# Startup tiles of a fused attention and mixture-of-experts kernel: a software pipeline whose last four steps stand inside the first attention body

## The chip, the cores and the metric

The kernel runs on one core of a Trainium2 chip. The metric is its device time in microseconds. A core has TensorE (matmuls; PE in the profile, PEld its weight loads), VectorE (DVE), ScalarE (ACT), GpSimd (POOL), and SyncE (SP), whose queue issues all the transfers here. Each engine works through a list of its own in order, and engines wait for each other at semaphores.

## The reference

For x of shape (4, 1024, 256), float32:

```
mod = (silu(c) @ wmod).reshape(4, 6, 1, 256)        # sa, ca, ga, sb, cb, gb
ga, gb = sign(g) * max(|g|, 0.25)
h = layernorm(x) * (1 + ca) + sa
qkv = h @ qkv_w.T + qkv_b                           # 16 heads of 16
q, k = rotate(q), rotate(k); q, k = q/|q|, k/|k|    # rotary, then unit length
attn = softmax(q k^T * 16**-0.5) v
x = x + ga * (attn @ out_w.T + out_b)
h = layernorm(x) * (1 + cb) + sb
x = x + gb * sparse_mixer_top2_of_8_experts(h)
```

## The kernel before

Attention comes first, then the experts; the change touches attention alone. The 4096 rows are 32 tiles of 128, eight to a batch (`TPB`). A tile goes through these stages:

- `ln`: statistics on VectorE (`bn_stats` and the five small operations of `variance`), the inverse root on GpSimd (`rsA`), the normalised tile `xnA` on VectorE.
- `proj`: TensorE transposes `xnA` (L678), `hTA` is scaled and shifted with `modT`, TensorE projects V (L686, four records) and Q and K together (L704), and VectorE adds the biases into `V` and `qk`.
- `rope`: four elementwise operations make `rc`; square, row sum `ss`, inverse norm `inv`; VectorE scales `rc` (L469), then splits it into a high and a low float16 part in `QK` (L480, L482; `a_split`).
- `turn`: four groups of matmuls with the identity turn `QK` over into a PSUM bank, and ScalarE copies each into `KT` or `QT` (L292, `t_copy`).

A body is one pair of four heads and half the queries of a batch; there are 32. It has 16 exponentials of 128x1024 (L327), two to each of its eight groups m, with the score matmuls ahead (L630) and the value matmuls behind (L658). `beside(w, m)` puts other tiles' stages between them. Body b carries `ln` of tile b+10, `proj` of b+9, `rope` of b+8 and `turn` of b+7. Every engine's list is the loop `for w in ALL`, in which the bodies -10 to -1 have no attention: they are the prologue, and in each the stages of a body run one after the other (the `not w.main` branches). There ScalarE takes the scaling of `hTA`, the square and a square root, and VectorE the rope (`turned_rows`) and a reciprocal. In a body with attention VectorE scales `hTA`, and GpSimd does the rope, the square and `inv` as a power of -0.5 (L371).

The order at the start: SyncE issues all loads. `wm` holds the modulation matrix, in the memory of the exponentials `EX`; `mod`, `gaB`, `wo` and `ob` lie there too. After silu TensorE computes `modT` for the first layer norm, and then the rows of all six modulation vectors (L605). VectorE makes the gates of them (`mod_rows`), they go to memory and come back spread over the partitions, and right ahead of body 0 `gates` multiplies the output projection and its bias by the gate (12 products). All engines wait for it (`setup` 5) ahead of body 0. From body 8 on the attention output of finished tiles is projected (`add`), normed (`norm`) and stored, beside the other work.

The two PSUM banks `psM` are shared by the stages beside attention: `bank(i, ...)` makes a matmul wait until the last content was read.

Of the kernel before, what the change touches and what calls it, by code (L numbers as in the profile page):

```python
# [7 lines left out]
ALU = mybir.AluOpType  # L8
# [21 lines left out]
PIECE = 256  # L30
LN_EPS = 1e-5
# [36 lines left out]
def attention(nc, x, qkv_wT, qkv_b, out_wT, out_b, cT, wmod, gate_w, ident, ident16, rope, mod_dram, x1_dram, h2_dram, LG):  # L68
    with ExitStack() as ctx:
# [30 lines left out]
        rc = sb("rc", [P, 2 * H, HD])  # L100
        rs_ = sb("rs_", [P, 2 * H, HD])
# [29 lines left out]
        gaB = EX[:, 3, :].rearrange("p (b d) -> p b d", b=B)  # L131
        late = EX[:, 4:7, :].rearrange("p a n -> p (a n)")
        mod = late[0:B, 0:6 * D]
        sgn = late[0:B, 6 * D:8 * D].rearrange("p (s d) -> p s d", s=2)
        wo = late[:, 8 * D:10 * D].rearrange("p (k d) -> p k d", k=KD)
        ob = late[:, 10 * D:11 * D]
# [8 lines left out]
        s_modw = sem("s_modw")  # L145
        s_modb = sem("s_modb")
        setup = sem("setup")
        silu_exp = sem("silu_exp")
# [58 lines left out]
        class Body:  # L207


            def __init__(self, b):  # L210
                def tile(t, n=NT):
                    return t if 0 <= t < n else None
                self.b = b
                self.main = 0 <= b < BODIES
                self.ln = tile(b + TPB + 2)
                self.proj = tile(b + TPB + 1)
                self.rope = tile(b + TPB)
                self.turn = tile(b + TPB - 1)
                self.out = tile(b - 1, BODIES)
                self.add = tile(b - TPB)  # L220
                self.norm = tile(b - TPB - 1)

        ALL = [Body(b) for b in range(-TPB - 2, BODIES + TPB + 1)]
# [11 lines left out]
        def mod_bank(n):  # L235
            return psO[n][0:B, :] if n < 2 else psS[1][0:B, 0, :]
# [4 lines left out]
        def _(sp):  # L241
            sp.dma_start(ct[:], cT.rearrange("(k p) b -> p k b", p=P)).then_inc(s_modw, 16)
            for u in range(2):
                sp.dma_start(xA[:, u, :], x_v[:, u, :]).then_inc(s_xA[u], 16)
            sp.dma_start(wm[:], wmod.rearrange("(k p) n -> p k n", p=P)).then_inc(s_modw, 16)
            sp.dma_start(wqkv[:], qkv_wT.rearrange("(k p) n -> p k n", p=P)).then_inc(s_w, 16)
            sp.dma_start(wo, out_wT.rearrange("(k p) n -> p k n", p=P)).then_inc(s_w, 16)
            sp.dma_start(qkvb[:], qkv_b.rearrange("(a n) -> a n", a=1).to_broadcast([P, 3 * D])).then_inc(s_w, 16)
            sp.dma_start(ob, out_b.rearrange("(a n) -> a n", a=1).to_broadcast([P, D])).then_inc(s_w, 16)
            sp.dma_start(idn[:], ident).then_inc(s_w, 16)  # L250
            sp.dma_start(idn16[:], ident16).then_inc(s_w, 16)
            sp.dma_start(rp[:], rope).then_inc(s_w, 16)
            sp.dma_start(gw[:], gate_w.rearrange("(k p) e -> p k e", p=P)).then_inc(s_w, 16)

            sp.wait_ge(mod_ready, 6)
            sp.dma_start(mod_dram, mod).then_inc(s_modb, 16)
            sp.wait_ge(s_modb, 16)
            m6 = mod_dram.rearrange("(a b) (s d) -> a b s d", a=1, s=6)
            sp.dma_start(gaB, m6[:, :, GA, :].to_broadcast([P, B, D])).then_inc(s_modb, 16)
            sp.dma_start(modB[:], m6[:, :, SB:CB + 1, :].to_broadcast([P, B, 2, D])).then_inc(s_modb, 16)  # L260
            for u in range(2):
                sp.dma_start(xC[:, u, :], x_v[:, u, :]).then_inc(s_xC[u], 16)

            x1_v = x1_dram.rearrange("(g p) d -> p g d", p=P)
            h2_v = h2_dram.rearrange("(g p) d -> p g d", p=P)
            for w in ALL:
# [9 lines left out]
                if w.ln is not None and w.ln + 2 < NT:  # L276
                    sp.wait_ge(a_xn, w.ln + 1)
                    sp.dma_start(xA[:, w.ln % 2, :], x_v[:, w.ln + 2, :]).then_inc(s_xA[w.ln % 2], 16)
# [5 lines left out]
        def _(act):  # L284
            act.wait_ge(s_modw, 32)
# [7 lines left out]

            def body(w):
                if not w.main:
                    if w.proj is not None:
                        after(act, mod_t, 1)
                        act.wait_ge(a_hT_ps, w.proj + 1)
                        bat = w.proj // TPB
                        for k in range(KD):  # L300
                            ins = nc.scalar.activation(hTA[:, k, :], psM[0][:, k * P:(k + 1) * P], ACT.Identity,
                                                       bias=modT[:, 0, k, bat:bat + 1], scale=modT[:, 1, k, bat:bat + 1])
                        ins.then_inc(a_hT, 1)
                    if w.turn is not None:
                        turned(w.turn, 0)
                    if w.rope is not None:
                        act.wait_ge(a_rope, w.rope + 1)
                        nc.scalar.activation(rs_[:], rc[:], ACT.Square).then_inc(a_sq, 1)
                    if w.turn is not None:
                        turned(w.turn, 1)  # L310
                    if w.rope is not None:
                        act.wait_ge(a_ss, w.rope + 1)
                        nc.scalar.sqrt(ss[:], ss[:]).then_inc(a_root, 1)
                    if w.turn is not None:
                        turned(w.turn, 2)
                        turned(w.turn, 3)
                    return
                if w.b == 0:
                    act.wait_ge(setup, 5)
                for j in range(UNITS):  # L320
# [4 lines left out]
                    elif n >= EXN:  # L325
                        act.wait_ge(b_pv, done[(n - EXN) // 2])
                    nc.scalar.activation(EX[:, n % EXN, :], psS[n % 2][:].rearrange("p h q -> p (h q)"), ACT.Exp,  # L327
                                         scale=SCALE).then_inc(b_exp, 1)
                    if w.turn is not None and j in (3, 11, 13, 15):
                        turned(w.turn, (3, 11, 13, 15).index(j))  # L330
            for w in ALL:
                body(w)

        @block.gpsimd
        def _(pool):
# [7 lines left out]

            def body(w):
                if w.add is not None:
                    c = w.add
                    pool.wait_ge(s_xC[c % 2], 16 * (c // 2) + 16)
                    after(pool, c_x1, c)
                    nc.gpsimd.tensor_tensor(xg[:], xC[:, c % 2, :], gob[:, c // TPB, :], ALU.add).then_inc(c_xg, 1)
                if w.norm is not None:  # L350
                    d, v, bat = w.norm, w.norm % 2, w.norm // TPB
                    pool.wait_ge(c_xn, d + 1)
# [4 lines left out]
                if w.rope is not None and w.main:  # L357
                    t = w.rope
                    cos = rp[:, t % TPB:t % TPB + 1, 0, :].to_broadcast([P, 2 * H, HD])
                    sine = rp[:, t % TPB:t % TPB + 1, 1, :].to_broadcast([P, 2 * H, HD])  # L360
                    pool.wait_ge(a_qk, t + 1)
                    pool.wait_ge(a_split, 2 * t)
                    nc.gpsimd.tensor_tensor(rc[:], qk[:], cos, ALU.mult)
                    nc.gpsimd.tensor_tensor(rs_[:, :, 0::2], qk[:, :, 1::2], sine[:, :, 0::2], ALU.mult)
                    nc.gpsimd.tensor_tensor(rs_[:, :, 1::2], qk[:, :, 0::2], sine[:, :, 1::2], ALU.mult).then_inc(a_turn, 1)
                    pool.wait_ge(a_turn, t + 1)
                    nc.gpsimd.tensor_tensor(rc[:], rc[:], rs_[:], ALU.add).then_inc(a_rope, 1)
                    pool.wait_ge(a_rope, t + 1)
                    nc.gpsimd.tensor_tensor(rs_[:], rc[:], rc[:], ALU.mult).then_inc(a_sq, 1)
                    pool.wait_ge(a_ss, t + 1)  # L370
                    nc.gpsimd.tensor_tensor(inv[:], ss[:], mhalf[:], ALU.pow).then_inc(a_inv, 1)  # L371
# [14 lines left out]
                if w.ln is not None:  # L386
                    t = w.ln
                    pool.wait_ge(a_step, 4 * t + 4)
                    nc.gpsimd.tensor_tensor(veA[:], mvA[:, 1:2], eps[:], ALU.add).then_inc(a_pool, 1)
                    pool.wait_ge(a_pool, t + 1)  # L390
                    nc.gpsimd.tensor_tensor(rsA[:], veA[:], mhalf[:, 0:1], ALU.pow).then_inc(a_rstd, 1)
            for w in ALL:
                if w.b == 0:
                    pool.wait_ge(setup, 5)
                    pool.wait_ge(s_modb, 48)
# [3 lines left out]
        def _(dve):  # L399

            dve.wait_ge(silu_exp, 1)
            nc.vector.tensor_scalar(ce[:], ce[:], 1.0, None, ALU.add).then_inc(silu_done, 1)
            dve.wait_ge(silu_done, 1)
            nc.vector.reciprocal(ce[:], ce[:]).then_inc(silu_done, 1)
            dve.wait_ge(silu_done, 2)
            nc.vector.tensor_tensor(cs[:], ct[:], ce[:], ALU.mult).then_inc(silu_done, 1)

            dve.wait_ge(mod_ps, 1)
            nc.vector.tensor_copy(modT[:, 0, :, :], psS[0][:, 0, 0:KD * B].rearrange("p (k b) -> p k b", k=KD))
            nc.vector.tensor_scalar(modT[:, 1, :, :], psS[0][:, 0, KD * B:2 * KD * B].rearrange("p (k b) -> p k b", k=KD),  # L410
                                    1.0, None, ALU.add).then_inc(mod_t, 1)

            def mod_rows():

                dve.wait_ge(mod_ps, 2)
                for n in range(3):
# [3 lines left out]
                m6 = mod.rearrange("b (s d) -> b s d", s=6)  # L420
                nc.vector.tensor_scalar(sgn, m6[:, GA::3, :], 0.0, 2.0, ALU.is_ge, ALU.mult).then_inc(mod_ready, 1)
                nc.vector.tensor_scalar(m6[:, CA::3, :], m6[:, CA::3, :], 1.0, None, ALU.add)
# [3 lines left out]
                nc.vector.tensor_tensor(m6[:, GA::3, :], m6[:, GA::3, :], sgn, ALU.mult).then_inc(mod_ready, 1)  # L426
# [889 lines left out]
```

## Time and profile before

| | |
|---|---|
| median of 3 runs | 1592.85 us (1592.28 to 1595.9) |
| the profiled execution's own time | 1592.92 us |
| its span, first to last instruction | 1590.7 us |
| granted TensorE clock, mean | 0.919 |
| busy: TensorE, ScalarE, VectorE, GpSimd | 84%, 64%, 60%, 37% |

The profile is of one execution. Its span is compared with its own time to see what lies around it. Busy shares are means over prologue, bodies and experts, and each stretch has limits of its own; `PEclk` is the share of full clock that TensorE was granted.

### The profile page before, as it was taken

What the parts mean: (1) busy time and instruction counts of PE and PEld (TensorE: products, weight loads), DVE (VectorE), ACT (ScalarE), POOL (GpSimd) and SP (SyncE); (2) the same over time, 40 slices, a digit from 0 to 9 for tenths busy, and PEclk for the clock granted to TensorE, in tenths of its full rate; (3) what the DMA queues carried; (4) which work ended last, traced back from release to release, by engine and by line L of the source; (5) the groups of instructions that cost most, each with busy time, mean ns of one, the idle gap of its engine ahead of it and who ended that gap; (6) DMA issues with size and microseconds to landing.
All of it is one profiled execution on the core that took longest, in us unless ns stands there. A gap on an engine that the chain in (4) does not pass through costs nothing. (4 is left out here: it accounts for less than half of the span.)

```text
span 1590.7 us, 32059 instructions
## 1 busy us (share of the span) xinstructions
PE 1341.6 (84%) x12332; PEld 886.9 (56%) x12332; DVE 947.1 (60%) x1725; ACT 1019.5 (64%) x1227; POOL 589.9 (37%) x625
## 2 busy tenths in 40 slices
PE   4545999999999999999742499999999999999950
PEld 2222333344444444333421388888888888888840
DVE  3555444455555554222439677777777778777738
ACT  1224888888888888999201466666666666667622
POOL 0002555666677666111323322323222222323114
PEclk9677999999999999999755699999999999999985
DMA  4000000000000000000115366666756575667536
GB/s 145 11 10 7 8 8 8 15 25 28 28 28 28 28 20 23 21 25 28 44 57 197 141 229 229 223 238 210 252 199 242 208 253 205 241 221 233 171 110 227
DMA packets 108676, 183.79 MB, mean 116 GB/s; under 512 B 7716, under 2 KB 82468, under 8 KB 108584
## 3 DMA queue, kind: packets, MB, share of 16 engines
q1 hardware_dynamic: 101096, 162.06, 29.4%
q0 software_dynamic: 7488, 20.46, 4.0%
q8 instruction: 63, 1.03, 0.3%
q14 instruction: 29, 0.24, 0.1%
HBM read 159.66 MB, written 22.83 MB: 115 GB/s over the span
## 5 line engine op out<-in xcount | busy, mean ns | idle before, releaser
L327 ACT ACTIVATE EX<-psS 128x1024 f32<-128x1024 f32 x512 | 506.3, 1049 | 88.6 <-PE psS L630 78.7
L1261 PE MATMUL psG<-xh,wh 128*128 128x256 f16 x1248 | 340.9, 273 | 3.7 <-issue 2.3
L1261 PE MATMUL psG<-xh,wl 128*128 128x256 f16 x1248 | 340.8, 273 | 0.0
L1261 PE MATMUL psG<-xl,wh 128*128 128x256 f16 x1248 | 340.8, 273 | 0.0
L658 PE MATMUL psO<-EX,V 128*17 128x256 f32 x4096 | 271.5, 383 | 0.0
L1142 DVE SCALAR_TENSOR_TENSOR wl<-wf,wh 128x2048 f16<-128x2048 f32 x117 | 266.8, 2281 | 0.0
L630 PE MATMUL psS<-QT,KT 64*128 64x512 f16 x1024 | 198.0, 388 | 35.4 <-ACT EX L327 23.4
L934 ACT ACTIVATE wh<-wf 128x2048 f16<-128x2048 f32 x117 | 223.7, 1912 | 0.0
L955 ACT ACTIVATE sg<-psG 128x512 f32<-128x512 f32 x156 | 93.1, 597 | 175.2 <-PE psG L1261 175.2
L1245 PE MATMUL psY<-wh,hh 128*128 128x256 f16 x624 | 170.2, 273 | 3.0 <-issue 3.0
L1245 PE MATMUL psY<-wl,hh 128*128 128x256 f16 x624 | 170.1, 273 | 0.0
L1245 PE MATMUL psY<-wh,hl 128*128 128x256 f16 x624 | 170.1, 273 | 0.0
L996 POOL TENSOR_TENSOR gate<-cnt 128x1 f32<-128x1 f32 x39 | 9.5, 243 | 406.6 <-DVE come L1183 397.5
L630 PEld LDWEIGHTS psS<-QT,KT 64*128 64x128 f16 x1024 | 49.1, 93 | 199.4 <-ACT EX L327 101.3
L371 POOL TENSOR_TENSOR inv<-ss,mhalf 128x32 f32<-128x32 f32 x24 | 130.6, 5443 | 67.0 <-DVE ss L545 67.0
L1179 DVE TENSOR_TENSOR hl<-hf,hh 128x512 f16<-128x512 f32 x156 | 107.0, 686 | 81.4 <-ACT hh L967 81.4
L658 PEld LDWEIGHTS psO<-EX,V 128*17 128x17 f32 x4096 | 94.2, 97 | 108.9 <-issue 57.9
L1169 DVE SCALAR_TENSOR_TENSOR hf<-psG,sg 128x512 f32<-128x512 f32 x156 | 107.5, 689 | 65.8 <-ACT sg L955 65.8
L1261 PEld LDWEIGHTS psG<-xh,wh 128*128 128x128 f16 x1248 | 122.3, 98 | 18.2 <-issue 2.5
L1261 PEld LDWEIGHTS psG<-xl,wh 128*128 128x128 f16 x1248 | 122.4, 98 | 14.3
L1261 PEld LDWEIGHTS psG<-xh,wl 128*128 128x128 f16 x1248 | 122.4, 98 | 14.3
L967 ACT CAST hh<-hf 128x512 f16<-128x512 f32 x156 | 96.1, 616 | 34.4 <-DVE hf L1169 34.4
(189 smaller groups left out, 1868.7 us busy)
## 6 DMA issues: line engine op xcount, KB each, us to landing
wf<-w SPq DMA_DIRECT2D x117, 1024.0 KB, 8.2
wf<-ys_dram SPq DMA_DIRECT2D x16, 512.0 KB, 6.0
xA<-x SPq DMA_DIRECT2D x32, 128.0 KB, 2.1
xC<-x SPq DMA_DIRECT2D x32, 128.0 KB, 2.2
x_dram<-x SPq DMA_DIRECT2D x32, 128.0 KB, 1.7
h_dram<-h SPq DMA_DIRECT2D x32, 128.0 KB, 1.7
X<-x_dram SPq DMA_DIRECT2D x1, 4096.0 KB, 14.7
y<-X SPq DMA_DIRECT2D x8, 512.0 KB, 3.5
```

What stands on the lines that cost most here:

```text
L327: nc.scalar.activation(EX[:, n % EXN, :], psS[n % 2][:].rearrange("p h q -> p (h q)"), ACT.Exp, scale=SCALE).then_inc(b_exp, 1)
L371: nc.gpsimd.tensor_tensor(inv[:], ss[:], mhalf[:], ALU.pow).then_inc(a_inv, 1)
L630: mm = nc.tensor.matmul(psS[n % 2][:, hh, :], KT[rows, bat % 2, 2 * quad + p, kt * P:(kt + 1) * P], QT[rows, bat % 2, 2 * quad + p, c * HA ...
L658: mm = nc.tensor.matmul(psO[c][32 * h:32 * h + HV, q:q + PIECE], V[:, t % VRING, quad * QUAD + h, :], EX[:, (2 * g + h // 2) % EXN, h % 2 ...
L934: nc.scalar.activation(wh[:, u, n, :], wf[:, u, n, :], ACT.Copy, scale=WS).then_inc(down_hi if n == W2 else up_hi, 1)
L955: nc.scalar.activation(sg[:, p % 2, :, :], psG[p % 2][:, :, 0, :], ACT.Silu, scale=1.0 / WS).then_inc(m_sg, 1)
L967: nc.scalar.copy(hh[:, u, p * GU:(p + 1) * GU, :], hf[:, p % 2, :, :]).then_inc(m_hh, 1)
L1142: nc.vector.scalar_tensor_tensor(out=wl[:, u, n, :], in0=wf[:, u, n, :], scalar=WS, in1=wh[:, u, n, :], op0=ALU.mult, op1=ALU.subtract).th ...
L1169: nc.vector.scalar_tensor_tensor(out=hf[:, p % 2, :, :], in0=psG[p % 2][:, :, 1, :], scalar=1.0 / WS, in1=sg[:, p % 2, :, :], op0=ALU.mult ...
L1179: nc.vector.tensor_tensor(hl[:, u, p * GU:(p + 1) * GU, :], hf[:, p % 2, :, :], hh[:, u, p * GU:(p + 1) * GU, :], ALU.subtract).then_inc(m ...
L1245: mm = nc.tensor.matmul(psY[v][:, r, :], (hh, hl)[a][:, v, f, r * P:(r + 1) * P], (wh, wl)[b_][:, v, W2, f * D:(f + 1) * D], start=(f == 0 ...
L1261: mm = nc.tensor.matmul(psG[p % 2][:, g, n, :], (wh, wl)[a][:, u, n, k * F + f * P:k * F + (f + 1) * P], (xh, xl)[b][:, u, k, :], start=(k ...
```

## The change

The ten prologue bodies go. In their place stand 11 steps, `STEPS_A`, in which each stage works on another tile: step s takes `ln` of tile s+1, `proj` of s, `rope` of s-1, `norm` (square, inverse norm, scale, splits) of s-2 and `turn` of s-3. Steps 0 to 6 run by themselves; steps 7 to 10 are put between the exponentials of body 0 by `INSIDE`: step 7 over the groups 0 to 2, and steps 8, 9 and 10 whole into groups 3, 4 and 5. Body 0 carries no stages of its own any more.

- In the steps GpSimd does the rope, but for tiles 6 to 8 (`ROPE_DVE`), which VectorE does. ScalarE does the scaling of `hTA`, the square and, newly, the high part of the split. The inverse norm is ScalarE's root and VectorE's reciprocal for tiles 0 to 4 (`SQRT`), GpSimd's power from tile 5 on.
- The Q and K projection of a step uses PSUM bank 0, after V's; bank 1 is left to the turns. `rc` and `rs_` have two buffers.
- The modulation matrix is loaded in two parts. `modT` needs the first. The matmuls for the other four vectors come behind step 1 on TensorE, and `mod_rows`, which now also zeroes `psO`, ahead of step 2 on VectorE. `gaB`, `wo` and `ob` have memory of their own.
- `gates` moves to VectorE's list ahead of body 2. The first to wait for it are the output stages in body 8.
- The loads are issued in another order, and silu waits for its own small load alone.

The core of the diff:

```diff
+STARTS = TPB + 3
+SQRT = 5
+ROPE_DVE = (6, 7, 8)
+INSIDE = ((7, 0, 3), (7, 3, 5), (7, 5, 7), (8, 0, 7), (9, 0, 7), (10, 0, 7), (0, 0, 0), (0, 0, 0))
...
+                self.ln = tile(s + 1, TPB + 2)
+                self.proj = tile(s, TPB + 1)
+                self.rope = tile(s - 1, TPB)
+                self.norm = tile(s - 2, TPB)
+                self.turn = tile(s - 3, TPB - 1)
...
+            def start(w, i):
+
+                if i == 0 and w.proj is not None:
+                    if w.s == 0:
+                        act.wait_ge(mod_t, 1)
+                    act.wait_ge(a_hT_ps, w.proj + 1)
...
+                if i == 1 and w.norm is not None:
+                    t = w.norm
+                    act.wait_ge(a_rope, t + 1)
+                    nc.scalar.activation(rs_[:, t % 2, :, :], rc[:, t % 2, :, :], ACT.Square).then_inc(a_sq, 1)
+                if i in (1, 2, 4, 6) and w.turn is not None:
+                    turned(w.turn, (1, 2, 4, 6).index(i))
+                if i == 2 and w.norm is not None and w.norm < SQRT:
+                    act.wait_ge(a_ss, w.norm + 1)
+                    nc.scalar.sqrt(ss[:], ss[:]).then_inc(a_root, 1)
+                if i == 5 and w.norm is not None:
+                    t = w.norm
+                    act.wait_ge(a_norm, t + 1)
+                    after(act, t_ps, 4 * (t - 1))
...
+                        ins = nc.scalar.copy((dst[:, :, 0::2, :], dst[:, :, 0:2, :])[q], full)
+                    ins.then_inc(a_split, 1)
...
+                    if w.b == 0 and j % 2:
+                        i, lo, hi = INSIDE[j // 2]
+                        for piece in range(lo, hi):
+                            start(STEPS_A[i], piece)
...
+            def inverse(t):
+                pool.wait_ge(a_ss, t + 1)
+                nc.gpsimd.tensor_tensor(inv[:], ss[:], mhalf[:], ALU.pow).then_inc(a_inv, 1)
...
+            def start(w):
+                if w.rope is not None and w.rope not in ROPE_DVE:
+                    turned_rows(w.rope)
+                if w.ln is not None:
+                    spread(w.ln)
+                if w.norm is not None and w.norm >= SQRT:
+                    inverse(w.norm)
...
+            def start(w):
+                if w.norm is not None:
+                    squares(w.norm)
+                if w.rope is not None and w.rope in ROPE_DVE:
+                    turned_rows(w.rope)
+                if w.ln is not None:
+                    stats(w.ln)
+                if w.norm is not None:
+                    if w.norm < SQRT:
+                        dve.wait_ge(a_root, w.norm + 1)
+                        nc.vector.reciprocal(inv[:], ss[:]).then_inc(a_inv, 1)
+                    norm_qk(w.norm)
+                if w.proj is not None:
+                    add_v(w.proj)
+                if w.ln is not None:
+                    normed(w.ln)
+                if w.norm is not None:
+                    low_qk(w.norm)
+                if w.proj is not None:
+                    add_qk(w.proj, 0)
...
+            for w in STEPS_A:
+                if w.s == 2:
+                    mod_rows()
+                start(w)
             for w in ALL:
-                if w.b == -TPB - 1:
-                    mod_rows()
-                    dve.wait_ge(s_w, 16 * 8)
-                    dve.wait_ge(setup, 3)
-                if w.b == 0:
+                if w.b == 2:
                     gates()
                 body(w)
...
+            def start(w, i):
+                if i == 0 and w.proj is not None:
+                    transposed(w.proj)
+                if i in (1, 2, 4, 6) and w.turn is not None:
+                    turn(w.turn, (1, 2, 4, 6).index(i))
+                if i == 3 and w.proj is not None:
+                    project_v(w.proj)
+                if i == 5 and w.proj is not None:
+                    project_qk(w.proj, 0)
...
+            for w in STEPS_A[:INSIDE[0][0]]:
+                for piece in range(7):
+                    start(w, piece)
+                if w.s == 1:
+                    mod_matmuls()
+            pe.wait_ge(mod_t, 1)
+            pe.wait_ge(o_zero, 1)
+            pe.wait_ge(setup, 3)
+            scores(0)
+            scores(1)
```

The first `start` is ScalarE's, with seven pieces; the second GpSimd's; the third VectorE's; the last TensorE's, with the same pieces.

## Rows read from the trace of the kernel before

**Rows 1.** Windows; after the stretch and its length each engine's busy time, clock, DMA

```profile
0.00:166.01 166.01, 86.52 (x402) 43.56 (x402) 86.54 (x221) 49.58 (x86) 20.97 (x37) 0.76 0.13 42
166.01:790.00 623.99, 589.68 (x6037) 255.94 (x6030) 273.72 (x766) 522.63 (x593) 343.43 (x315) 0.99 0.07 23
```

**Rows 2.** Timeline of one prologue tile: start, duration, engine, line, operation

```profile
113.09 0.68 DVE L461 TENSOR_TENSOR rc<-qk,rp 128x512 f32<-128x512 f32 x1
...
114.02 0.80 ACT L301 ACTIVATE hTA<-psM,modT 128x128 f32<-128x128 f32 x2 [4.45 <-PE psM L678]
...
114.97 2.05 PE L686 MATMUL psM<-wqkv,hTA 128*128 128x256 f32 x4 [0.62 <-ACT hTA L301]
115.21 0.63 ACT L308 ACTIVATE rs_<-rc 128x512 f32<-128x512 f32 x1
116.81 2.48 PE L704 MATMUL psM<-wqkv,hTA 128*128 128x512 f32 x4
...
117.39 0.67 DVE L545 TENSOR_REDUCE ss<-rs_ 128x32 f32<-128x512 f32 x1
119.33 0.69 DVE L549 TENSOR_TENSOR qk<-psM,qkvb 128x512 f32<-128x512 f32 x1 [1.26 <-PE psM L704]
...
121.26 0.35 DVE L564 RECIPROCAL inv<-ss 128x32 f32<-128x32 f32 x1 [1.24 <-ACT ss L313]
...
121.64 0.69 DVE L469 SCALAR_TENSOR_TENSOR rc<-inv,rc 128x512 f32<-128x512 f32 x1
...
123.17 1.29 DVE L482 TENSOR_TENSOR QK<-rc,QK 128x512 f16<-128x512 f32 x2
...
125.35 0.16 DVE L453 SCALAR_TENSOR_TENSOR mvA<-dfA 128x1 f32<-128x1 f32 x1
...
126.77 0.68 DVE L461 TENSOR_TENSOR rc<-qk,rp 128x512 f32<-128x512 f32 x1
```

**Rows 3.** Start of the kernel: timeline, then the DMA issue of gate_w

```profile
8.03 0.89 SPq L253 DMA_DIRECT2D gw<-gate_w  x1
...
20.47 1.88 PE L605 MATMUL psS<-EX,cs 128*4 128x512 f32 x4
...
22.28 0.44 PE L678 MATMUL psM<-idn,xnA 128*128 128x128 f32 x2
...
26.57 0.68 DVE L430 TENSOR_TENSOR EX<-EX 4x512 f32<-4x512 f32 x1
...
gw<-gate_w SPq DMA_DIRECT2D x1, 8.0 KB, 7.4
```

**Rows 4.** Timeline of the first three bodies

```profile
136.93 1.28 ACT L327 ACT_TABLE_LOAD   x1
...
145.68 3.77 ACT L327 ACTIVATE EX<-psS 128x1024 f32<-128x1024 f32 x4 [7.47 <-DVE gob L440]
...
166.01 3.94 ACT L327 ACTIVATE EX<-psS 128x1024 f32<-128x1024 f32 x4
...
168.82 0.44 PE L678 MATMUL psM<-idn,xnA 128*128 128x128 f32 x2
...
175.96 1.98 PE L704 MATMUL psM<-wqkv,hTA 128*128 128x512 f32 x4
...
186.03 1.26 POOL L363 TENSOR_TENSOR rc<-qk,rp 128x512 f32<-128x512 f32 x1
186.10 1.35 DVE L583 TENSOR_SCALAR xnA<-xA,mvA,rsA 128x256 f32<-128x256 f32 x1 [0.92 <-POOL rsA L391]
...
189.04 1.27 POOL L367 TENSOR_TENSOR rc<-rc,rs_ 128x512 f32<-128x512 f32 x1
...
190.60 1.13 PE L686 MATMUL psM<-wqkv,hTA 128*128 128x256 f32 x4
```

**Rows 5.** Timelines of VectorE and GpSimd late in attention

```profile
601.87 5.44 POOL L371 TENSOR_TENSOR inv<-ss,mhalf 128x32 f32<-128x32 f32 x1 [1.98 <-DVE ss L545]
...
605.81 0.16 DVE L446 TENSOR_TENSOR dfC<-bnC 128x2 f32<-128x2 f32 x1
...
628.36 1.00 POOL L349 TENSOR_TENSOR xg<-xC,gob 128x256 f32<-128x256 f32 x1
...
628.81 1.70 DVE L482 TENSOR_TENSOR QK<-rc,QK 128x512 f16<-128x512 f32 x2
```

More of the change, by code:

```diff
@@ L214, in __init__ @@
                 self.main = 0 <= b < BODIES
[L215 to L218, printed above, removed]
+                self.ln = tile(b + TPB + 2) if b else None
+                self.proj = tile(b + TPB + 1) if b else None
+                self.rope = tile(b + TPB) if b else None
+                self.turn = tile(b + TPB - 1) if b else None
                 self.out = tile(b - 1, BODIES)
@@ L221, in __init__, with tile @@
                 self.norm = tile(b - TPB - 1)
-        ALL = [Body(b) for b in range(-TPB - 2, BODIES + TPB + 1)]
+        ALL = [Body(b) for b in range(BODIES + TPB + 1)]
+        class Start:
+            def __init__(self, s):
+                def tile(t, last):
+                    return t if 0 <= t <= last else None
+                self.s = s
+                self.ln = tile(s + 1, TPB + 2)
[3 more added lines that the diff above has]
+                self.turn = tile(s - 3, TPB - 1)
+        STEPS_A = [Start(i) for i in range(STARTS)]
         order = [8 * b + g for b in range(BODIES + 1) for at in PV_AT for g in at if 0 <= 8 * b + g < BODIES * GROUPS]
@@ L294, in body @@
             def body(w):
                 if not w.main:
[L296 to L313, printed above, removed]
@@ L399, in _ @@
         def _(dve):
[L401 to L411, printed above, removed]
             def mod_rows():
                 dve.wait_ge(mod_ps, 2)
-                for n in range(3):
+                for n in range(2):
                     ins = nc.vector.tensor_copy(mod[:, n * 512:(n + 1) * 512], mod_bank(n))
@@ new lines, in high_qk, with low_qk @@
+                for q in range(2):
+                    full, high, low = parts(t, q)
+                    ins = nc.vector.tensor_copy(high, full)
+                ins.then_inc(a_split, 1)
+            def low_qk(t):
+                dve.wait_ge(a_split, 2 * t + 1)
+                for q in range(2):
+                    full, high, low = parts(t, q)
+                    ins = nc.vector.tensor_tensor(low, full, QK[:, t % 2, q, :, 0:1, :].to_broadcast([P, H, 2, HD]), ALU.subtract)
+                ins.then_inc(a_split, 1)
@@ new lines, in squares, with stats, normed @@
+            def squares(t):
+                dve.wait_ge(a_sq, t + 1)
+                nc.vector.tensor_reduce(ss[:], rs_[:, t % 2, :, :], AX.X, ALU.add).then_inc(a_ss, 1)
+            def stats(t):
+                dve.wait_ge(s_xA[t % 2], 16 * (t // 2) + 16)
+                nc.vector.bn_stats(bnA[:], xA[:, t % 2, :]).then_inc(a_step, 1)
+                variance(a_step, t, bnA, mvA, dfA)
+            def normed(t):
+                dve.wait_ge(a_rstd, t + 1)
+                after(dve, a_hT_ps, t)
+                nc.vector.tensor_scalar(xnA[:], xA[:, t % 2, :], mvA[:, 0:1], rsA[:, 0:1],
+                                        ALU.subtract, ALU.mult).then_inc(a_xn, 1)
@@ L514, in body @@
                     ins.then_inc(a_hT, 1)
-                if w.rope is not None and not w.main:
-                    turned_rows(w.rope)
                 if o is not None:
@@ L670, in turn, with transposed, project_v, project_qk @@
                 mm.then_inc(t_ps, 1)
+            def transposed(t):
+                pe.wait_ge(a_xn, t + 1)
+                out = bank(0, a_hT, t + 1)
+                for k in range(KD):
+                    mm = nc.tensor.transpose(out[:, k * P:(k + 1) * P], xnA[:, k * P:(k + 1) * P], idn[:])
+                mm.then_inc(a_hT_ps, 1)
+            def project_v(t):
+                pe.wait_ge(a_hT, t + 1)
+                out = bank(0, a_v, t + 1)
+                for k in range(KD):
+                    mm = nc.tensor.matmul(out[:, 0:D], hTA[:, k, :], wqkv[:, k, 2 * D:3 * D],
+                                          start=(k == 0), stop=(k == KD - 1))
+                mm.then_inc(a_v_ps, 1)
+            def project_qk(t, i):
+                out = bank(i, a_qk, t + 1)
+                for k in range(KD):
+                    mm = nc.tensor.matmul(out[:, :], hTA[:, k, :], wqkv[:, k, 0:2 * D],
+                                          start=(k == 0), stop=(k == KD - 1))
+                mm.then_inc(a_qk_ps, 1)
+            def start(w, i):
[7 more added lines that the diff above has]
+                    project_qk(w.proj, 0)
             def beside(w, m):
@@ L674, in beside @@
                 if m == 0 and t is not None:
-                    pe.wait_ge(a_xn, t + 1)
-                    out = bank(0, a_hT, t + 1)
-                    for k in range(KD):
-                        mm = nc.tensor.transpose(out[:, k * P:(k + 1) * P], xnA[:, k * P:(k + 1) * P], idn[:])
-                    mm.then_inc(a_hT_ps, 1)
+                    transposed(t)
                 if m == 0 and w.turn is not None:
@@ L682, in beside @@
                 if m == 1 and t is not None:
-                    pe.wait_ge(a_hT, t + 1)
-                    out = bank(0, a_v, t + 1)
-                    for k in range(KD):
-                        mm = nc.tensor.matmul(out[:, 0:D], hTA[:, k, :], wqkv[:, k, 2 * D:3 * D],
-                                              start=(k == 0), stop=(k == KD - 1))
-                    mm.then_inc(a_v_ps, 1)
+                    project_v(t)
                 if m == 2 and c is not None:
@@ L727, in beside @@
                     mm.then_inc(c_lg_ps, 1)
+            for w in STEPS_A[:INSIDE[0][0]]:
+                for piece in range(7):
+                    start(w, piece)
+                if w.s == 1:
[5 more added lines that the diff above has]
+            scores(1)
             for w in ALL:
```

264 lines of the change are left out of this document (146 added, 118 removed).

## The prediction

> **What bounds the kernel now.** I read the windows first, to see which stretch the diff touches. Up to 166.0 us, where the second attention body takes its first exponential, TensorE works 52% of the time at a granted clock of 0.76 [rows 1]. The bodies after it and the experts stay as they are, but for one job put into the third body. So the question is when that exponential comes (166.01 now, [rows 4]) and what the third body loses.
>
> The timeline of one prologue tile comes next. Rope starts at 113.09 and, for the next tile, at 126.77: 13.68 us a tile, and the pattern repeats [rows 2]. TensorE, ScalarE and VectorE take turns: rope, square, row sum, root, reciprocal, scale, two splits and the statistics of the next tile are one VectorE list, which must end before the next tile's transpose can be made. GpSimd does almost nothing. Then come the gate products, 12 of them, which the first exponential awaits until 145.68 [rows 4].
>
> The sum is made against the profiled execution: span 1590.7, own time 1592.92, median of the three runs 1592.85. The two agree, so differences in the span are taken over to the median.
>
> **The new prologue up to step 7.** T is where the bias add of the previous tile ends (T0 is when the weights are in).
> - Start. Both kernels need all eight weight loads. The last, gate_w, was issued at 8.03 us and lands 7.4 us later [rows 3]; with one issue more (about half a microsecond, of which the queue's draining hides most) I take 15.6. The normalise of tile 0 is 0.5, so the first transpose comes at 16.1, and not at 22.3, behind the modulation matmuls [rows 3].
> - Step 0, TensorE at the low clock: transposes 0.7 (an estimate between the 0.44 of [rows 3] and its double), scale 0.8, V 2.05, its bias 0.4 (estimate, half the columns of L549), QK 2.9 (between 2.48, which is partly fast, and 3.6), bias 0.69 [rows 2], hand-offs 0.4: it ends at 24.1. Step 1 is partly at the full clock, 6.5: 30.6.
> - The modulation now stands between steps 1 and 2. TensorE's QK ends near 29.3; eight pieces of 0.43 to 0.47 (four took 1.88, [rows 3]) end at 32.7. VectorE's row work ran from 22.35 (20.47 plus 1.88) to 27.25 [rows 3], 4.9; one copy fewer, two zeroings more, 5.2: 38.0. Then row sum 0.67, statistics 1.1 (from the split's end at 124.4 to 125.5), reciprocal 0.35, scale 0.69, V bias 0.4 [rows 2], with hand-offs 3.3: 41.3. TensorE has idled 6 us, so QK costs 3.6 (1.98 at the full clock, [rows 4], times 2.05/1.13, V's ratio), bias 0.7: step 2 ends at 45.6.
> - Steps 3 to 6, each from T: transposes 0.5, scale 1.4, square 2.0, row sum 2.7, the statistics. Here the new GpSimd rope matters. Its four operations fill T+0.1 to T+4.3 (186.03 to 190.31 in [rows 4]). The trace shows such operations and VectorE's shutting each other out: L583 took 1.35 for a usual 0.4, behind L363 [rows 4]; L482's pair took 1.70 and not 1.29, having started while L349 ran [rows 2, 5]. The statistics' small additions read two operands from SBUF as L482 does, so I let the first wait for T+4.3. Statistics end at 5.05, reciprocal 5.4, scale 6.1; from there ScalarE's high split 1.15 (new; bounded by one and two squares of 0.63, [rows 2], issued one behind the other), low split 1.25, QK bias 0.7, hand-offs 0.15: 9.35, beside which V bias and QK (2.0) are done by 8.6 at the full clock. I take 9.4 for a step. Without the lock it is 8.2; with TensorE at the low clock QK ends near 10 and the step is 10.7. I take the full clock: the longest hole in TensorE's step is about 2 us, while now it stands still for some 4 us ahead of each tile's transposes (ScalarE waited 4.45 for them, [rows 2]). Steps 3 to 6: 37.6, so T7 = 83.2.
>
> The Trainium skill ("SBUF — State Buffer", section "Who interferes with whom") speaks against the change: a VectorE instruction with two SBUF inputs and a GpSimd instruction that reads SBUF lock each other out for the whole instruction. The two collisions above agree; but in [rows 5] L446, with two SBUF inputs, took its 0.16 in the middle of a 5.44 power. Read strictly, the rule keeps every step at 9.4; without it, it is 8.2.
>
> **The steps inside the first body.** Exponentials run in pairs on ScalarE, 0.97 apart [rows 4], and each step's pieces stand in that same list. So a step that isn't done holds back the next pair.
> - Steps 7 to 10 take the inverse norm from GpSimd's power, 5.44 [rows 5], instead of ScalarE's root. In GpSimd's list the power stands behind `spread` of the next tile, which stands behind VectorE's statistics, which stand behind VectorE's rope (tiles 6 to 8). The V bias stands behind the scale.
> - A whole step between two pairs, counted from the end of an exponential: remaining value and score matmuls and transposes 1.35 (in [rows 4] the transposes start at 168.82, 0.9 after the second exponential, and take 0.44), scale to 2.3, square 2.8, row sum 3.55, rope 2.1 (113.09 to 115.2, [rows 2]) 5.6, statistics 6.75, spread 0.85 with its hand-offs 7.65, power 13.1, scale 13.8, V bias 14.25, QK at the low clock after 8 us of idling 17.85, turn and its copy 1.2, 19.0, the pair of exponentials 21.0. Twice (steps 8, 9): 42.
> - Step 7 from T7: table load 1.3 ([rows 4]) and two exponentials 3.6, then the same chain with the other pairs under the power: 24.0.
> - Step 10 has no projection: square, row sum, power, scale, high split, last turn 9.3, then four exponentials with their matmuls 4.1: 13.4.
> - Sum 24 + 42 + 13.4 = 79.4. The second body starts at 83.2 + 79.4 = 162.6, 3.4 earlier than 166.0.
>
> What was 145.7 us of prologue and a body of 20.3 becomes 83 and 79: about all that the pipeline gains, the chains inside the body give back. If they kept QK at the full clock, 1.5 a step is gained, 4.5 in all.
>
> **The gate products** leave the prologue (this is in the 162.6) and stand at the head of VectorE's list of the third body. L583 ended there at 187.45 and TensorE issued V at 190.60 [rows 4]. Twelve products of 0.35 (L549 takes 0.69 for twice the columns) are 4.2, the scaling of hTA behind them 0.7: V could start at 193.0 at the earliest, a stall of 2.4, as GpSimd's L364 must end first. Behind them wait the output copy and everything else of that list, which has slack. If each of GpSimd's remaining rope and square operations gets in between, 3.2 more: 5.6. TensorE gets back at most the 0.7 a body that it waits. I take 3.5, in the middle, as the collisions show single blocked operations and not who wins a row of them.
>
> Everything else I cost at nothing. The reloads wait for `a_xn` one or two steps ahead of use; the modulation's round trip through memory is needed only by body 2; a second buffer of rc and rs_ only takes a wait away from GpSimd, which isn't the limit in the bodies.
>
> Sum: -3.4 + 3.5 = +0.1, so 1593.0.
>
> **Rivals.**
> - *The forecast*: both terms cancel, 1590 to 1596. For it: every inner step is one chain by program order. Chance 0.42, of which 0.36 within 0.2% (about what a measurement tells from nothing) and 0.03 beyond it on either side.
> - *The lock doesn't bite*: steps of 8.2 (4 x 1.1 + 0.6 for step 1 = 5.0) and gate products at 1.8: 1592.9 - 3.4 - 5.0 + 1.8 = 1586.3. For it: L446 beside the power [rows 5], and ScalarE or TensorE may be fast enough elsewhere (QK at the full clock in the inner steps, to 1582). Against it: the two collisions. It decides when the statistics end by T+4.3. Chance 0.30.
> - *TensorE stays at its low clock through the startup*: QK then ends behind the low split, 10.7 a step, 1.3 x 4 and 0.8 in step 1: +6, 1599. For it: the prologue's V at 2.05, and 0.76 granted [rows 1, 2]. Against it: the denser matmuls. It decides when QK takes over 2.7. Chance 0.22, slower.
> - *The inner steps hide behind the exponentials*, and the first body stays near 20 us: 83.2 + 20.3 is 62 us early, 1530. The program order of ScalarE speaks against it. A half-way case (17 and not 21 a group) gives about 1580. Chance together 0.06.
>
> **How the numbers follow.** Faster 0.03 + 0.30 + 0.06 = 0.39, same 0.36, slower 0.22 + 0.03 = 0.25. The likeliest case has the point, 1593.0, its own range 1589 to 1597. For 8 in 10 the range takes in the second case with part of its fast end and the third: 1583 to 1600.
>
> **What would show it.** Bias adds of steps 3 to 6 every 9.4 us, the first exponential near 85, the 17th near 162.6; a statistics chain of 2.3 and not 1.1 from the row sum in the standalone steps, and of 1.1 in the inner ones; three groups of ScalarE idling some 9 us for the scale; in the third body TensorE's V some 3 us late. The forecast is wrong if the inner groups are far from 21 us, or a step from 9.4.

## The result: 8 us slower, outside the range

The changed kernel takes 1600.67 us (median of 6 runs, 1596.36 to 1605.52) against 1592.59 (6 runs, 1591.64 to 1595.9): a ratio of 1.0049, with a 95% interval of 1.0034 to 1.0063. The forecast was 1593.0, "same", in 1583 to 1600. The profiled execution of the changed kernel was the fastest of the six, 1596.36, so its trace explains only about half of the loss. A second trace, of the run `again`, is of the slowest of that run's five executions, 1605.29. Both are read here, and their mean (1600.8) lies at the median.

These are the windows of the two, with the columns of [rows 1], over the stretch of steps 3 to 6, first of the changed kernel's first trace, then of its second.

```profile
45.00:85.00 40.00, 24.02 (x107) 12.98 (x106) 26.34 (x58) 18.66 (x40) 21.47 (x24) 0.84 0.20 62
```

```profile
45.00:85.00 40.00, 27.57 (x98) 14.45 (x97) 23.26 (x53) 16.90 (x36) 20.38 (x23) 0.63 0.20 60
```

The same kernel was granted 0.84 of TensorE's clock in one execution and 0.63 in the other. The timelines show what hangs on it: QK of step 3 and 4 at the full clock and mixed (first trace), and both at the low clock (second trace).

```profile
54.56 1.98 PE L806 MATMUL psM<-wqkv,hTA 128*128 128x512 f32 x4 [0.84 <-DVE V L569]
...
63.45 3.03 PE L806 MATMUL psM<-wqkv,hTA 128*128 128x512 f32 x4 [2.15 <-DVE V L569]
```

```profile
54.28 3.78 PE L806 MATMUL psM<-wqkv,hTA 128*128 128x512 f32 x4 [0.65 <-DVE V L569]
...
64.93 3.78 PE L806 MATMUL psM<-wqkv,hTA 128*128 128x512 f32 x4 [1.62 <-DVE V L569]
```

The ends of the QK bias adds (T in the prediction) from step 0 on:

| | 0 | 1 | 2 | 3 | 4 | 5 | 6 |
|---|---|---|---|---|---|---|---|
| forecast | 24.1 | 30.6 | 45.6 | 55.0 | 64.4 | 73.8 | 83.2 |
| first trace | 24.3 | 32.2 | 48.4 | 57.3 | 67.2 | 76.9 | 85.8 |
| second trace | 23.9 | 32.5 | 48.1 | 58.8 | 69.4 | 80.1 | 88.9 |

For the stretches behind them the best mark is the copy into KT behind the fourth exponential of a body. These are ScalarE's rows of the second, third and fourth body and the last copy of all, first of the kernel before, then of the changed kernel's first and second trace.

```profile
169.85 0.58 ACT L292 CAST KT<-psM 128x512 f16<-128x512 f32 x1
...
189.41 0.58 ACT L292 CAST KT<-psM 128x512 f16<-128x512 f32 x1
...
208.97 0.58 ACT L292 CAST KT<-psM 128x512 f16<-128x512 f32 x1
...
647.64 0.62 ACT L292 CAST KT<-psM 128x512 f16<-128x512 f32 x1
```

```profile
167.31 0.58 ACT L322 CAST KT<-psM 128x512 f16<-128x512 f32 x1
...
186.87 0.58 ACT L322 CAST KT<-psM 128x512 f16<-128x512 f32 x1
...
213.32 0.58 ACT L322 CAST KT<-psM 128x512 f16<-128x512 f32 x1
...
651.99 0.62 ACT L322 CAST KT<-psM 128x512 f16<-128x512 f32 x1
```

```profile
171.87 0.58 ACT L322 CAST KT<-psM 128x512 f16<-128x512 f32 x1
...
191.43 0.58 ACT L322 CAST KT<-psM 128x512 f16<-128x512 f32 x1
...
217.92 0.58 ACT L322 CAST KT<-psM 128x512 f16<-128x512 f32 x1
...
656.52 0.62 ACT L322 CAST KT<-psM 128x512 f16<-128x512 f32 x1
```

In the first trace the second body is 2.5 us early (forecast: 3.4), as is the third. The fourth is 4.35 late, and so is the last copy. In the second trace the same marks are 2.0, 2.0, 8.95 and 8.9 late. So the third body costs 6.9 in each, and nothing changes from there to the end of attention.

The third body's timeline answers to the end of [rows 4]; first VectorE's and GpSimd's rows among the gate products, then TensorE's V and values.

```profile
184.84 2.06 DVE L496 TENSOR_TENSOR wog<-wo,gaB 128x256 f32<-128x256 f32 x2
...
185.59 1.02 POOL L398 TENSOR_TENSOR rs_<-qk,rp 128x256 f32<-128x256 f32 x1
...
186.82 1.50 DVE L497 TENSOR_TENSOR gob<-ob,gaB 128x256 f32<-128x256 f32 x1
...
188.24 1.59 DVE L496 TENSOR_TENSOR wog<-wo,gaB 128x256 f32<-128x256 f32 x2
...
191.76 0.41 DVE L497 TENSOR_TENSOR gob<-ob,gaB 128x256 f32<-128x256 f32 x1
...
192.96 2.04 PE L799 MATMUL psM<-wqkv,hTA 128*128 128x256 f32 x4 [4.83 <-DVE hTA L624]
...
195.48 1.91 PE L774 MATMUL psO<-EX,V 128*17 128x256 f32 x16
```

While GpSimd works, VectorE's products take turns with its operations: a single one lasts 1.50 with its wait, and one beside which GpSimd is idle 0.41. The twelve end at 192.17, 7.3 after their start, and TensorE waits 4.83 for `hTA`. Then it is at its low clock (0.50 granted from 192.9 to 197.0): V takes 2.04 and not 1.13, sixteen value matmuls 1.91 and not 1.06.

### The profile page after: what moved, and what is told of

Read it like the earlier page. It is cut to its first block and busy times, and to the rows that moved or that the text cites. A ratio compares the mean times of both kernels' runs of the same rounds, so it can differ in the third digit from the quotient of the medians.

```text
span 1594.5 us, 32042 instructions
## 1 busy us (share of the span) xinstructions
PE 1339.4 (84%) x12328; PEld 882.8 (55%) x12328; DVE 937.1 (59%) x1681; ACT 1030.1 (65%) x1245; POOL 629.9 (40%) x647
## 5 line engine op out<-in xcount | busy, mean ns | idle before, releaser
L404 POOL TENSOR_TENSOR inv<-ss,mhalf 128x32 f32<-128x32 f32 x27 | 146.9, 5440 | 85.2 <-DVE ss L554 85.2
```

## The experiments

The first time of each entry is the median of its runs, and "before" is that of the kernel before on the same chip in the same session. The changed kernel is the base unless another is named, and "less" without a name is against its 1600.06 in the run `again`.

**The changed kernel again.**

> The changed kernel once more, unaltered. Its one trace explains only 4.4 of the 8 us by which its median is slower: it was the fastest of its six runs (1596.4 against a median of 1600.7), and the others show a granted clock of 0.914 to 0.918 against its 0.922. Theory A: the rest is TensorE's clock in the startup steps, which falls out otherwise from run to run; then a second trace has some of steps 3 to 6 at 10 us or more where QK is slow, the second body starts later than 163.6, and the time is near 1600. Rival B: the rest lies outside the startup (the experts); then the second body starts at 163.6 again and the stretch after 213 us is longer than 1381 us.

1600.06 (before 1591.48, ratio 1.0050, 1.0037 to 1.0062). The trace has steps 3 to 5 of 10.7 and step 6 of 8.9, as theory A wants it, and the second body starts at 168.2 (its copy at 171.87, less 3.7). From the last copy to the end it takes 947.0, against 942.5 in the first trace, so a part of B holds as well: the experts' stretch varies too, by half of the difference between these two executions. There TensorE was busy 799.1 us for 794.8, at a mean granted clock of 0.90 for 0.91.

**The kernel before, three more traces.**

> The kernel before, unaltered, for a second trace. From the last copy into KT to the end (the experts, nearly) its first trace took 943.1 us, and eight traces of kernels with the new startup took 942.5 to 947.0, 944.5 in the mean, with the same instructions. Theory A (that stretch varies by itself): a second trace has another value within 942 to 947, and the startup keeps its 13.7 us a tile and its 166.0. Rival B (the new kernels lengthen it): 943.1 again, within 0.3.

> The kernel before, once more. From the last copy into KT to the end its two traces took 943.1 and 942.9 us; ten traces of kernels with the new startup took 942.5 to 947.0, 944.5 in the mean. Theory A (that stretch varies by itself in every kernel): this or the next trace lies outside 942.7 to 943.3. Rival B (the new kernels lengthen it by 1.6 in the mean): both lie within.

> The same as the run ahead of it, for the spread: theory A has a value between 943.5 and 947 in one of the two, rival B has both at 943.

The first gave 1592.27 against 1592.62 (ratio 0.9999, 0.9990 to 1.0009), the others one execution each, 1590.11 and 1592.56. From the last copy to the end the four traces of the kernel before took 943.1, 942.9, 942.8 and 943.9. The last of them lies outside B's bounds and so speaks for A, weakly: the mean is 943.2, against 944.5 for ten traces with the new startup. The instructions are the same, and the length goes with TensorE's clock: in the eight stretches of 943.9 and more TensorE is busy for 796.0 us or more, in the six others for 794.4 to 794.8, whichever kernel it is. Why the new kernels are more often among the longer ones stays open. The traces also show that the one the forecast stood on was the latest of four in the startup: the second body's first copy at 169.85, then 168.39, 167.33 and 168.59, and the last copy at 646.3 in the mean, not 647.64. The last prologue tiles take 13.7 us in all four, and the earlier ones, of 12.4 to 14.6, agree within 0.4. Against this mean the changed kernel ends attention 5.7 and 10.2 us late, 8.0 in the mean: as much as the medians differ.

**The gate products under GpSimd's power in step 8.**

```diff
+                    if w.s == 8:
+                        gates()
                     norm_qk(w.norm)
...
-                if w.b == 2:
-                    gates()
                 body(w)
```

> The gate products stand in VectorE's list of step 8, ahead of the scale, where VectorE waits some 6 us for GpSimd's power. In the trace of the changed kernel they moved the start of the fourth body from 2.5 us early to 4.35 late against the kernel before: 6.9 us. Theory A (they delay TensorE's V, blocked by GpSimd's rope): all 6.9 come back, near 1593.5, and the third body is 19.6 us again. Rival B (that body is late for another reason, such as the new buffers): it stays near 26 us and the time near 1600.

1594.02 (before 1591.48, ratio 1.0016, 1.0006 to 1.0027): 6.0 less than the changed kernel. Theory A. The third body's copy comes at 189.50 and the fourth's at 209.06, 19.6 apart. VectorE's and GpSimd's rows of step 8:

```profile
116.97 0.76 DVE L496 TENSOR_TENSOR wog<-wo,gaB 128x256 f32<-128x256 f32 x2
...
120.05 0.75 DVE L496 TENSOR_TENSOR wog<-wo,gaB 128x256 f32<-128x256 f32 x2
```

```profile
118.10 5.59 POOL L404 TENSOR_TENSOR inv<-ss,mhalf 128x32 f32<-128x32 f32 x1
```

All twelve, of the same shape as in the third body, run from 116.97 to 121.13. The last eight run beside the power at their usual pace, two in 0.75 (the second row). The power took 5.59 for 5.43. It does not lock VectorE out as the rope operations do.

**The power ahead of spread.** In GpSimd's `start`:

```diff
-                if w.ln is not None:
-                    spread(w.ln)
                 if w.norm is not None and w.norm >= SQRT:
                     inverse(w.norm)
+                if w.ln is not None:
+                    spread(w.ln)
```

> In GpSimd's list the power of a step stands ahead of spread, so it starts when the row sum is done and no longer waits for VectorE's rope and statistics. Theory A (each inner step is one serial chain): steps 7, 8 and 9 lose 3.2 to 4.1 us each, 10 to 12 together, about 1589. Rival B (TensorE's and ScalarE's lists pace the inner steps, the power is beside them): no change, about 1600. Step 10 has no spread and stays.

1591.94 (before 1591.48, ratio 1.0004, 0.9994 to 1.0014): 8.1 less. Theory A in kind; 10 to 12 was too much. Steps 8 and 9 fall from 20.2 and 20.4 to 16.7 and 16.8, as expected, but step 7 takes 22.6 and not 19.9: there the scale is done early, and QK waits for TensorE's and ScalarE's lists instead, and is at the low clock (3.44 and not 1.98). That is 4.4 for the three steps together. Up to the last copy its trace is 5.3 ahead of the mean of the changed kernel's two; the rest of the 8.1 lies in the experts' stretch (942.7 against 944.7 in the mean) and between this execution, 1593.41, and the median, and the move did not bring it. This is how a step of the changed kernel looks inside the body, to set beside it: step 8 of the first trace, from row sum to the next exponential.

```profile
110.24 0.69 DVE L554 TENSOR_REDUCE ss<-rs_ 128x32 f32<-128x512 f32 x1 [4.56 <-ACT rs_ L338]
...
114.83 5.43 POOL L404 TENSOR_TENSOR inv<-ss,mhalf 128x32 f32<-128x32 f32 x1
120.30 0.69 DVE L528 SCALAR_TENSOR_TENSOR rc<-inv,rc 128x512 f32<-128x512 f32 x1 [6.33 <-POOL inv L404]
...
121.38 3.78 PE L806 MATMUL psM<-wqkv,hTA 128*128 128x512 f32 x4 [9.11 <-DVE V L569]
...
126.11 1.95 ACT L366 ACTIVATE EX<-psS 128x1024 f32<-128x1024 f32 x2
```

The power starts 3.9 after the row sum's end, with rope, statistics and spread between, and TensorE stands still for 9.1 us for the V bias.

**Root and reciprocal in all steps.** The edit is `SQRT = 9`, and a wait of GpSimd's square of tile 9 for the row sum of tile 8, which its own power gave before.

> All nine startup tiles take ScalarE's root and VectorE's reciprocal; GpSimd's power isn't used in the steps. This puts two table loads of 1.28 into each inner step on ScalarE, of which the one for the root should lie beside VectorE's work. Theory A (the power of 5.44 is on the chain): 4.7 less in steps 8 and 9, 3 to 4 in 7 and 10, about 16 together, 1584. Rival B: the table loads stand in the way of the copies and exponentials and eat half of it or more, 1592 or later.

1591.99 (before 1591.48, ratio 1.0006, 0.9996 to 1.0016): 8.1 less, not 16. The truth lies between the theories, at B's number. ScalarE's rows of step 7 show table loads to the root and back ahead of an exponential:

```profile
95.54 1.28 ACT L343 ACT_TABLE_LOAD   x1
...
97.08 1.28 ACT L366 ACT_TABLE_LOAD   x1
```

Step 8 falls to 13.9, step 9 to 16.7, but step 7 rises to 22.3: the two pairs of exponentials that would have run beside the power now follow the root's table load, and V waits for them. Up to the last copy (648.72) this trace is 5.5 ahead of the mean of the changed kernel's two.

**Both small moves.**

> Both small moves together: the gate products in step 8 under GpSimd's power, and the power ahead of spread. Alone they took 6 and 8 us off. Theory A (separate places: third body, and inner steps 7 and 8): the sum of 14, less what the products now cost because VectorE waits for less of the power (4.2 of work against a wait that was 5.4 and is now about 1.3: some 3 back): 1588 to 1590. Rival B (a common cause, such as GpSimd's place in time): no more than the better one, 1592.

1587.44 (before 1593.05, ratio 0.9962, 0.9950 to 0.9974), 5.6 us faster than before. Taken from 8.6 slower (the run `again`), the two moves bring 14.2, as much as their sum, 14.2. Of the 3 us that I expected back, 1.1 shows in step 8, which takes 17.9 and not 16.8 as in `power_first`: the power ends at 121.78, but the products run from 118.91 to 123.02, and the scale behind them starts at 122.94. Step 7 hides it, at 19.4 and not 22.6, as its QK is at the full clock (1.98).

```profile
115.97 5.81 POOL L404 TENSOR_TENSOR inv<-ss,mhalf 128x32 f32<-128x32 f32 x1 [10.99 <-DVE ss L554]
...
121.75 1.92 POOL L408 TENSOR_TENSOR veA<-mvA,eps 128x1 f32<-128x1 f32 x1
...
122.94 0.68 DVE L528 SCALAR_TENSOR_TENSOR rc<-inv,rc 128x512 f32<-128x512 f32 x1
```

GpSimd's L408 takes 1.92 here beside the last products and 0.19 in the changed kernel: here VectorE holds GpSimd up.

**Rope on VectorE for all startup tiles.** `ROPE_DVE = tuple(range(9))`.

> The changed kernel with VectorE doing the rope of all startup tiles, so GpSimd does almost nothing beside the statistics. Theory A (the two engines shut each other out for 1.1 us a step): the statistics of steps 1 to 6 take 1.1 again, and a step grows by the rope's 2.1 less 1.1, to 10 or so; +1 a step, 5 us in all, 1605. Rival B (no lock, the long L503 or L504 is a quirk of the record): +2.1 a step, 11 us, 1611.

1607.22 (before 1593.05, ratio 1.0080, 1.0062 to 1.0098), 14.2 slower than before, 5.6 more than the changed kernel: theory A. The steps say the same when those at one clock are compared: step 5, with QK at 1.98, takes 9.8 for 8.9, and steps 3 and 6, with QK at 3.78, take 11.8 and 11.6 for 10.7. The row of step 3's statistics in the changed kernel, with GpSimd's rope beside it, and the row of step 4's here, with none:

```profile
51.43 1.28 POOL L400 TENSOR_TENSOR rc<-rc,rs_ 128x512 f32<-128x512 f32 x1
51.51 1.23 DVE L504 TENSOR_TENSOR dfA<-bnA 128x1 f32<-128x1 f32 x1
```

```profile
66.58 0.15 DVE L504 TENSOR_TENSOR dfA<-bnA 128x1 f32<-128x1 f32 x1
```

**TensorE kept busy.** Ahead of QK in steps 0 to 6:

```diff
+                    if w.s < WARM:
+                        for _ in range(60 if w.s == 2 else 24):
+                            nc.tensor.matmul(psS[1][:, 0, 0:P], idn16[:], idn16[:], start=True, stop=True)
                     project_qk(w.proj, 0)
```

> The changed kernel with 24 matmuls of 128 columns ahead of each QK projection of steps 0 to 6 (60 in step 2), into PSUM that nothing reads: TensorE works where it would wait for VectorE. The two traces of the changed kernel have steps 3 to 6 of 8.9, 9.9, 9.7, 8.9 and of 10.7, 10.7, 10.7, 8.9. Theory A (steps of 10 are those with TensorE at its low clock): all are 8.9 to 9.2, the fourth tile's pace holds, step 2 is shorter by 1 to 1.5; the median falls by 4 to 6 us, to 1595, and the runs lie closer. Rival B (the spread is in the experts or elsewhere): the added matmuls cost nothing or a little and the median stays at 1600.

1598.30 (before 1593.05, ratio 1.0029, 1.0016 to 1.0042): 5.2 slower than before instead of 8.6. The intervals of the two ratios overlap, so the 3.4 alone would be weak; 4 to 6 was expected, and the runs lie no closer (1593.61 to 1601.18). The trace bears theory A out in kind: in the window of steps 3 to 6 the granted clock is 0.91, and QK takes 1.94 to 1.98 in each.

```profile
45.00:85.00 40.00, 27.03 (x206) 18.46 (x204) 26.11 (x57) 20.91 (x42) 21.55 (x24) 0.91 0.19 61
```

Step 6 ends at 83.15 instead of 85.8 or 88.9; steps 3 to 6 take 9.4, 9.5, 8.9 and 8.9. The first two are longer than expected although QK is fast: there the added matmuls themselves hold QK up, which starts 6.7 and 6.8 after the step's start and not 6.1. What is left of the loss lies behind it: the gates, and inner steps of 19.9, 20.2 and 22.0.

**Steps alone.** All 11 steps ahead of body 0:

```diff
-SQRT = 5
-ROPE_DVE = (6, 7, 8)
-INSIDE = ((7, 0, 3), (7, 3, 5), (7, 5, 7), (8, 0, 7), (9, 0, 7), (10, 0, 7), (0, 0, 0), (0, 0, 0))
+SQRT = 9
+ROPE_DVE = ()
+INSIDE = ((STARTS, 0, 0),) + 7 * ((0, 0, 0),)
...
+            gates()
             for w in ALL:
-                if w.b == 2:
-                    gates()
                 body(w)
```

> All 11 steps stand alone and none in the body; root and reciprocal for all tiles, rope on GpSimd for all, the gate products beside body 0, in which VectorE has nothing else. Theory A (the inner steps, of 20 us each, give back what the pipeline gains): three more steps at 9 to 10.7, one short one of 7, then a body of 20.3: the second body starts near 144 and not at 163.6, and with the gates 26 us go, about 1574. Rival B (the steps gain only because the exponentials hide a part of them): 4 x 9.7 and 20.3 are 59 against 78, but the time stays within 5 us of 1592.

1566.66 (before 1593.05, ratio 0.9828, 0.9814 to 0.9843): 26.4 us faster than before. B is out, and A's 1574 was too cautious: it took 26 us off the changed kernel, and 35 go. The edit is more than the placing of the steps, as it also puts the root in the power's place and moves the gate products. These two alone gave 8.1 and 6.0 in the runs above, which leaves some 21 us for the placing, an estimate, as the placing by itself was not run. ScalarE's rows: the first five exponentials of body 0, and the first copy of the second body.

```profile
124.46 4.69 ACT L366 ACTIVATE EX<-psS 128x1024 f32<-128x1024 f32 x5
...
144.43 0.58 ACT L322 CAST KT<-psM 128x512 f16<-128x512 f32 x1
```

Steps 3 to 9 take 9.7 in the mean, at 8.9 to 10.7; and body 0 takes 16.2 and not 20.3, since nothing of the stages stands in it. The second body's copy is 25.4 earlier than in the first trace of before, 24.1 than in the mean of four.

**Steps alone, TensorE kept busy.** The added matmuls in all steps (`WARM = 11`).

> Steps alone, and in each of the 11 the added matmuls ahead of QK. With them the steps of the changed kernel took 9.0 in the mean and not 9.3 to 10. Theory A: 10 steps at 8.9 to 9.1 save 3 to 6 us, 1562 to 1564, the quickest of all. Rival B: steps alone already has most steps at the full clock (8.9 to 10.7 in its trace), the gain is below what can be measured, 1566.

1561.00 (before 1592.62, ratio 0.9794, 0.9780 to 0.9808): theory A, and the fastest kernel here, 31.6 us ahead of the kernel before. Of its 5 runs, at 1556.21 to 1562.83, none is slower than the fastest of steps alone, 1563.75. The second body's copy:

```profile
137.44 0.58 ACT L323 CAST KT<-psM 128x512 f16<-128x512 f32 x1
```

## Why the prediction was wrong

- **Which stretches the change touches**: right. From the fourth body to the last copy nothing changed. The median of the whole differs as the end of attention does.
- **Start and step 0**: right, 24.1 against 24.3 and 23.9; the loads were in at 15.1, half a microsecond sooner than taken.
- **Steps 1 and 2**: too short. QK took 3.78 in step 1 (I let it be partly fast), and VectorE's lists waited for the modulation matmuls, 4.65 for 3.4. T3 was 48.4 and 48.1, not 45.6. With QK at 1.94, in `kept_busy`, step 1 takes the 6.5 of the forecast; here it took 7.9 and 8.6.
- **The lock in steps 3 to 6**: right in its place and its size, as one of the small additions waits until T+4.3, and the rope on VectorE takes it away. A step was 8.9 where TensorE had its full clock, not 9.4; the statistics ended 0.3 sooner than worked out.
- **TensorE's clock in the steps**: wrong, and one of the two terms that sank the forecast. I took one value where the kernel has two. A step of 8.9 becomes 10.7 at the low clock, and which of them an execution gets varies: in the first trace two of the four steps were mixed (9.9 and 9.7), in the second three were at it. My rival put the low clock at 10.7 a step and 1599 in all and gave it 0.22. That the longest hole would be some 2 us and not 4 was no reason to expect the upper level. Step 6 ended 2.6 and 5.7 us late, 4.1 in the mean; 1.5 of this arose in steps 3 to 6 and 2.6 in steps 1 and 2, where 1.7 lie in step 1, with QK at the low clock.
- **The inner steps**: right in the chain of steps 8 and 9 and in the sum, but the sum owes something to luck. From the end of one pair of exponentials to the next, as the prediction counts, steps 8 and 9 took 20.4 each in the first trace and 20.4 and 22.0 in the second, for 21.0 (in the 22.0 the sixteen value matmuls ahead of the transposes are at the low clock, 1.91). Step 7 took 21.9 and 21.8, not 24.0, and there ScalarE waited only 0.9 for the scale, where I had written some 9; step 10 took 15.1, not 13.4. The two misses nearly cancel: the whole from T7 to the second body was 79.4, and is 77.8 and 79.2. `power_first` shows the chain's worth, 3.5 in steps 8 and 9, but also that step 7 has another limit, as it gave 2.7 back. The judgement that the body gives back what the pipeline gains is borne out by `steps_alone`, 26 us faster than before, though part of that is the root and the moved products.
- **The gate products**: mis-sized, 6.9 where I took 3.5 (6.0 in the medians). V started 4.9 late, inside my bounds of 2.4 and 5.6; the turn-taking with GpSimd was real, and I should have priced it at that bound. The rest, 2, was in no bound: after the wait TensorE was at its low clock, and V and the value matmuls took almost twice as long. I had even let TensorE win 0.7 back.
- **The reference point**: 1.3 us. The trace of before in which the second body began at 166.0 was the latest of four; 164.7 is their mean. A forecast against the median should not take a single startup for it.

Sum: -3.4 in the forecast for the second body; 4.1 later at step 6, 0.9 sooner in the body, 1.3 from the reference, is +1.1 (measured 1.05). With 6.9 for the gates it is 8.0. The medians differ by 8.1 and 8.6. Not settled is the experts' stretch, longer by 1.3 in the mean of ten traces, but in the changed kernel's own two 942.5 and 947.0.

The Trainium skill ("SBUF — State Buffer", section "Who interferes with whom") has the lock last for the whole GpSimd instruction. By the rope operations the traces agree (1.23 for 0.15 beside L400). By the power they don't: in step 8 of `gates_in_step8` eight products with two SBUF inputs ran in the midst of it, 0.34 apart. For this kernel the measurement decides, and says where VectorE's two-operand work is free: beside the power.

## What to carry to other kernels

A software pipeline gains where its stages stand alone, and gives it back where a step's longest chain is laid into a list that has other work: an exponential behind a step's last copy waits for all of it, so count a step inside as its serial chain, not as its busy time. Before a moved block of work is called cheap, look at what the other engine does at that very time and at what TensorE's clock does after the wait. If TensorE's level is open, price both levels, and look at several executions: here it was worth 3 us from run to run, and a few idle matmuls, spent where it would wait anyway, bought most of it back. They are not free where the wait is short: in `kept_busy` they held QK up by 0.6 to 0.7 in two steps.

## What was new of the hardware

- The same program has the same steps at 8.9 or 10.7 us from one execution to the next, with a granted clock of 0.84 or 0.63 over 40 us. Before, the pattern of 13.7 us repeated in all four traces.
- GpSimd's power of 128x32 elements takes 5.43, and 5.59 to 5.81 with VectorE's two-operand work beside it, which runs at its own pace; elementwise GpSimd operations and such VectorE work hold each other up, whoever comes first (VectorE's L504 1.23 for 0.15 beside GpSimd's rope, GpSimd's L408 1.92 for 0.19 beside the products).
